# Sample-wise rounds four apart, layer weights in the place of gathered rows, early rounds summed one by one

**Profile.** How to read it: one execution, slowest core, us unless ns; L and a number is a source line. 1 busy time by engine, 2 the same in 40 slices (tenths; PEclk the granted TensorE clock), 3 DMA queues, 4 the chain that set the end, 5 groups by cost and what they waited for, 6 DMA issues and landing times.

```text
span 469.7 us, 9786 instructions
## 1 busy us (share of the span) xinstructions
PE 428.6 (91%) x2880; PEld 232.6 (50%) x2880; DVE 326.2 (69%) x333; ACT 332.7 (71%) x2600; POOL 242.7 (52%) x261
## 2 busy tenths in 40 slices
PE   0277999979999998989999999999999999999997
PEld 0144455545655545445654455555645555544432
DVE  2156888867878886878788788888887779730011
ACT  2228798899658997999389989994889699701101
POOL 6777777777777777777777777773000000000000
PEclk9999999998999999989999999999999999999999
DMA  4444444112223211111111111111000000000000
GB/s 161 118 117 147 131 124 123 27 26 50 50 58 87 49 29 28 29 26 27 29 27 27 29 26 30 28 28 17 1 2 1 1 2 1 1 2 0 0 0 0
DMA packets 12214, 19.52 MB, mean 42 GB/s; under 512 B 5089, under 2 KB 5217, under 8 KB 12162
## 3 DMA queue, kind: packets, MB, share of 16 engines
q0 software_dynamic: 8192, 8.40, 9.7%
q1 hardware_dynamic: 3682, 10.36, 6.9%
q10 hardware_dynamic: 288, 0.13, 0.2%
HBM read 18.88 MB, written 0.00 MB: 40 GB/s over the span
## 4 chain that ended last, share of the span: by engine, by line
PE 70%; ACT 10%; issue 7%; DVE 7%; POOL 5%; DMA 1%; DVEq 0%; ACTq 0%; POOLq 0%
PE t_ps L530 26%; PE z_ps L549 17%; PE t_ps L518 10%; ACT prod_nat L416 8%; POOL x_nat L353 5%; PE t_ps L602 4%; DVE prod L473 4%; PE t_ps L615 3%; PE xt_ps L499 3%; PE t_ps L532 2%; PE z_ps L560 2%; DVE prod_nat L457 2%; ACT x_junk L385 2%; PE xt_ps L602 2%; DVE x L444 1%
## 5 line engine op out<-in xcount | busy, mean ns | idle before, releaser
L353 POOL DMA_INDIRECT x_nat<-in_tbl,ids_all x256 | 242.2, 946 | 78.9 <-issue 75.3
L416 ACT ACTIVATE prod_nat<-prod_nat 128x64 f32<-128x64 f32 x1024 | 244.7, 240 | 15.0 <-DVE prod_nat L457 14.7
L473 DVE TENSOR_TENSOR prod<-t_ps,x 128x1024 f32<-128x1024 f32 x176 | 206.2, 1214 | 19.6 <-PE t_ps L532 17.3
L530 PE MATMUL t_ps<-x,k_sb 64*128 64x256 f32 x768 | 197.9, 396 | 12.1 <-DVE prod_nat L457 4.5
L416 ACT ACTIVATION_READ_ACCUMULATOR prod_nat<-prod_nat 128x1 f32 x1024 | 191.0, 187 | 0.0
L532 PE MATMUL t_ps<-x,k_sb 64*128 64x256 f32 x704 | 183.3, 397 | 0.0
L530 PEld LDWEIGHTS t_ps<-x,k_sb 64*128 64x128 f32 x768 | 138.3, 190 | 62.4 <-issue 47.6
L532 PEld LDWEIGHTS t_ps<-x,k_sb 64*128 64x128 f32 x704 | 125.9, 190 | 0.0
L457 DVE TENSOR_TENSOR prod_nat<-t_ps,x_nat 128x1024 f32<-128x1024 f32 x64 | 77.0, 1216 | 21.9 <-PE t_ps L518 14.0
L549 PE MATMUL z_ps<-prod,select 128*32 128x512 f32 x768 | 89.0, 596 | 0.0
L385 ACT ACTIVATE x_junk<-x_nat 128x64 f32<-128x64 f32 x256 | 61.4, 241 | 24.2 <-DMA x_nat<-in_tbl,ids_all 24.1
(11 more groups left out here) (41 smaller groups left out, 142.5 us busy)
## 6 DMA issues: line engine op xcount, KB each, us to landing
k_sb<-in_kmat SPq DMA_DIRECT2D x16, 512.0 KB, 3.4
x_nat<-in_tbl,ids_all POOLq DMA_INDIRECT x256, 2.5
w_sb<-in_w SPq DMA_DIRECT2D x4, 256.0 KB
w_sb<-in_w SPq DMA_DIRECT2D x1, 512.0 KB
w_sb<-in_w SPq DMA_DIRECT2D x2, 128.0 KB
z_sb<-in_dense_t SPq DMA_DIRECT2D x2, 64.0 KB
ids_all<-in_ids ACTq DMA_DIRECT2D x1, 96.0 KB, 4.0
ids_all<-in_ids ACTq DMA_DIRECT2D x1, 32.0 KB, 1.6
```

Source lines behind the costliest of these rows:

```text
L353: nc.gpsimd.indirect_dma_start(x_nat[:, b % X_BLOCKS, c, D * f:D * f + D], None, tables[f], bass.IndirectOffsetOnAxis(ap=ids_all[:, at:at ...
L416: last = nc.scalar.activation(part, part, COPY, accum_out=z_nat[:, gen % 2, c, k % SUB, row:row + 1])
L473: last = nc.vector.tensor_tensor(dst[:, :, at:at + n, :], src[:, :, at:at + n, :], xj, ALU.mult)
L530: nc.tensor.matmul(t_ps[:, s % T_SLOTS, j * W:j * W + W], k_sb[0:D, at], x2_of(b)[0:D, a, :], start=True, stop=True)
```

**Old kernel.**

| what | value |
|---|---|
| time, median of 3 runs | 470.15 us |
| the profiled execution's own time, and its span | 471.75 us, 469.7 us |
| TensorE matmuls busy | 428.6 us, 91% of the span |
| VectorE busy | 326.2 us, 69% |
| ScalarE busy | 332.7 us, 71% |
| GpSimd busy | 242.7 us, 52% |
| bytes moved by DMA | 19.52 MB |
| chain that ended last, largest shares | TensorE 70%, ScalarE 10%, issue 7%, VectorE 7%, GpSimd 5% |

**Computes.**

```python
e = jnp.stack([tbl_0[ids[:, 0]], ..., tbl_31[ids[:, 31]]], axis=1)   # 1024 x 32 x 64
z = jnp.sum(e, axis=-1)                                             # 1024 x 32
outer = jnp.einsum('bpd,pde,bpe->bp', e[:, II, :], kernels, e[:, JJ, :])   # 496 pairs i < j
h = jnp.concatenate([z, outer, dense_ctx], axis=1)                  # 1024 x 544
h = jnp.maximum(h @ W_top1 + b_top1, 0.0)                           # 544 x 512
h = jnp.maximum(h @ W_top2 + b_top2, 0.0)                           # 512 x 256
y = h @ W_top3
```

**Patch.** Three constants of the schedule differ, the layer weights lose their own buffers and are loaded into the space of the gathered rows of the third block (block number 2), one slot is added to `prod_nat` and two to `prod`, and the first six transposed rounds get batches of their own that may be issued where the plan has TensorE waiting for a pair.

```diff
-NAT_ROUNDS = [2, 6, 9, 13, 16, 20, 23, 26]
+NAT_ROUNDS = [2, 6, 10, 13, 18, 22, 26, 30]
...
-    P_SLOTS = 8
-    NAT_SLOTS = 2
+    P_SLOTS = 10
+    NAT_SLOTS = 3
...
+    EARLY_LAG, EARLY_ROUNDS = 1, 6
...
-        w1_sb = sb("w1_sb", [PART, Z_TILES, H1])
-        w2_sb = sb("w2_sb", [PART, N1, H2])
...
+        W_BLOCK = BLOCKS - 2
+        w_all = x_nat[:, W_BLOCK % X_BLOCKS, :, :].rearrange("p c n -> p (c n)")
+        w1_sb = w_all[:, 0:Z_TILES * H1].rearrange("p (t n) -> p t n", n=H1)
+        w2_sb = w_all[:, Z_TILES * H1:Z_TILES * H1 + N1 * H2].rearrange("p (k n) -> p k n", n=H2)
...
-        BATCHES = []
+        BATCHES = [[g] for g in T_ROUNDS[:EARLY_ROUNDS]]
         for gen in range(ALL_GENS):
-            here = [g for g in T_ROUNDS if g // ROUNDS_A_Z == gen]
+            here = [g for g in T_ROUNDS[EARLY_ROUNDS:] if g // ROUNDS_A_Z == gen]
             BATCHES += [here[k:k + A_BATCH] for k in range(0, len(here), A_BATCH)]
...
+            elif batches < EARLY_ROUNDS and units - EARLY_LAG >= A_ROUND * (BATCHES[batches][-1] + 1):
+
+                sum_batch()
             else:
                 now = max(now, FIRST + EVERY * (pairs + 1))
+        plan += [("reduce", s) for s in NAT_SUPERS[reduced:]]
         plan.append(("layer 1", 0))
...
-            for zt in range(LAST_Z):
-                pair_gathered(NF + 4 + 2 * zt)
-                sp.dma_start(w1_sb[:, zt, :], w1[:, zt]).then_inc(s_w, 16)
-            pair_gathered(NF + 4 + 2 * LAST_Z)
+            sp.wait_ge(s_prod, (W_BLOCK + 1) * S)
+            sp.wait_ge(s_xt, (W_BLOCK + 1) * NF)
+            sp.wait_ge(s_xsum, (W_BLOCK + 1) * NF)
+            sp.dma_start(w1_sb[:, 0:LAST_Z, :], w1[:, 0:LAST_Z]).then_inc(s_w, 16)
...
-                    pe.wait_ge(s_w, 16 * (LAST_Z + 3))
+                    pe.wait_ge(s_w, 64)
```

More of the change, by code:

```diff
@@ L248, in build @@
             sum_batch()
-        assert reduced == len(NAT_SUPERS) and summed == BLOCKS
+        assert summed == BLOCKS
         z_order = []
@@ L317, in _ @@
             sp.dma_start(w3_sb[:, :], w3).then_inc(s_small, 16)
-            for zt in range(LAST_Z):
-                pair_gathered(NF + 4 + 2 * zt)
-                sp.dma_start(w1_sb[:, zt, :], w1[:, zt]).then_inc(s_w, 16)
-            pair_gathered(NF + 4 + 2 * LAST_Z)
+            sp.wait_ge(s_prod, (W_BLOCK + 1) * S)
+            sp.wait_ge(s_xt, (W_BLOCK + 1) * NF)
+            sp.wait_ge(s_xsum, (W_BLOCK + 1) * NF)
+            sp.dma_start(w1_sb[:, 0:LAST_Z, :], w1[:, 0:LAST_Z]).then_inc(s_w, 16)
             sp.dma_start(w1_sb[0:D, LAST_Z, :], w1[0:D, LAST_Z]).then_inc(s_w, 16)
             sp.dma_start(w1_sb[D:PART, LAST_Z, :], w1[0:D, LAST_Z]).then_inc(s_w, 16)
-            sp.dma_start(w2_sb[:, :, :].rearrange("p (t k) n -> p t (k n)", t=2), w2).then_inc(s_w, 16)
+            sp.dma_start(w2_sb.rearrange("p (t k) n -> p t (k n)", t=2), w2).then_inc(s_w, 16)
             sp.wait_ge(s_hact, evicted(len(LAYERS) - 1)[0])
```

**Outcome.** Run time went up by 2.3%.

The changed kernel takes 481.74 us (median of 6 runs, 478.75 to 483.24), the kernel before 470.18 us in the runs beside it. The ratio is 1.0231, 95% interval 1.0199 to 1.0263: the change makes the kernel 2.3% slower.

The account below looks back on a forecast made before the run. TensorE was taken to bound the kernel from about 39 us on, after waiting for gathered rows. Sum: 470.15 - 3.5 (early sums) - 4.5 (buffer waits) - 1.5 (clock) = 460.7 us, range 454.5 to 467.

Parts of the forecast that it names:

- the check of round 30's deadline: End of a block: round 30's reductions on ScalarE end before the last sums at 429 us, so no cost.
- the strongest way to slower: Block's end: rounds 26 and 30 leave ScalarE behind, sums wait 1 to 2 us per generation; 474 us, chance of slower 0.06.
- Waits for the buffer: Sample-wise rounds: even spacing and a third buffer remove 4.5 of 7.7 us of TensorE's waits for prod_nat and z_sb copy.
- Clock: Two stretches with those TensorE waits, at granted clock 0.97 against 1.00 beside them: 1.5 us comes back.
- Early sums: Early rounds: first six selector sums issued singly, about four falling into gather waits; gain 3 to 4 us, taken as 3.5.
- Late weights and more `prod` slots: Weights loaded after third block's products end near 329 us, used at 414, cost nothing; two more product slots remove no wait.

**Why the prediction was wrong.**

It forecast 460.7 us and a gain; measured were 481.74 us and a loss of 2.3%.

**The main cause** is a wait of TensorE at the end of a generation, in three of the eight generations, 9.8 us in all, for ScalarE to finish the reductions of round 30. Round 30 is the last but one before the sums. ScalarE starts its reductions late, because it works its queue in order and a copy into a buffer with one slot (`x_other`) stands ahead of them, blocked until TensorE has read the slot; at the end of the first block a finished product stood 1.7 us behind it. With a second slot for that copy, the instructions and their order unchanged, the kernel took 467.82 us and the waits shrank to 1.1 us. With the last sample-wise round moved from 30 to 28 the waits went, at 467.35 us, and the copy was not blocked any more either; with all eight rounds at their old places the kernel took 465.37 us. Between the changed kernel and the one with the second slot the profiled spans differ by 11.6 us. Of these 9.8 - 1.1 = 8.7 us are waits. The clock, at 0.986 and 0.993 on average, is worth about 6.7 - 3.3 = 3.4 us more, an estimate by (1 - clock) times the span; the two together are 0.5 us too much.

**The step that failed** is the check of round 30's deadline. The prediction said that its reductions end before the last sums, at 429 us, and looked at the end of the last block alone. There it held: in the changed kernel the reductions ended at 428.9 us and the sums they feed began at 441.4 us, since the first layer's matmuls stand in between and the copy ahead of them was not blocked. In the three blocks before it nothing stands there but a few steps and three rounds of sums. The prediction did name this way to a loss, as the strongest way to slower, at 1 to 2 us in each of eight generations and 474 us, but gave it a chance of 0.06. It came in three generations, with 3.1 to 3.4 us each, and the lower clock on top. The blocked copy was not in it: the kernel before already had it, 11.7 us of ScalarE's waits in three generations, and it cost nothing there because no reduction stood behind it.

**This step is not the whole miss.** With the second slot for the copy the kernel took 467.82 us, still 7.1 us above the forecast and a gain of 0.5% only. The terms below say where these went. Rounds four apart are no gain over the old places either: with the old places, and all else of the change, the kernel took 465.37 us, 2.5 us less than four apart with the copy freed. The waits that the spacing adds are about as long: 1.1 us for the reductions, 0.8 us once for the sums of the pairs and 0.4 us more for the `z_sb` copy. The kernel before less the waits that went, plus these, gives 470.3 - 4.5 + 2.3 = 468.1 us, an estimate close to the 467.82 measured.

**Waits for the buffer, 4.5 us expected.** The mechanism held: the 4.5 us of TensorE's waits for `prod_nat` went. The prediction gave both causes as one term. They are two, and each takes the waits away by itself. With the old places and two slots the waits were 4.7 us and the kernel took 471.79 us; with the old places and three slots they were 0.3 us and it took 465.37 us; with rounds four apart, two slots and the second slot for the blocked copy VectorE had no wait for ScalarE's reductions and it took 468.63 us. The 3.2 us of waits for the `z_sb` copy, which the prediction counted among the 7.7 us of which most would go, did not; they were 3.7 us.

**Clock, 1.5 us expected back.** It went the other way: over its six runs the changed kernel had a mean clock of 0.979 to 0.989, over 16 runs the kernel before had 0.993 to 1.000. The new waits of 3.1 to 3.4 us came where those for `prod_nat` had been at most 2.0 us. The term was also as large as it could be. The two low stretches of the kernel before stand in the profiled execution, at 0.993; five of its 16 runs had 1.000 and took 468.7 to 469.1 us, about 1.4 us under their median of 470.3. With the waits for the reductions gone (last round at 28) the clock was 0.993 to 0.996, so none of it came back: the low stretches behind the `prod_nat` waits were gone from its profile, and one behind the early sums had come.

**Early sums, 3.5 us expected.** They gave nothing that could be measured: 479.66 us without them and 481.74 us with them, with overlapping intervals. Two rounds and not four fell into the gather waits, and TensorE then waited 2.17 us where a copy stood behind two products in VectorE's queue, with the mean clock at 0.83 in the 10 us around it and at 1.00 without the early sums. TensorE's idle time up to 60 us fell by 2.7 us, and 2.4 us of it came back up to 84 us. The term counted what moves into the gather waits and nothing for the new order behind them.

**Late weights and more `prod` slots, 0 us expected.** No run speaks against it. With the old places and two `prod_nat` slots, but late weights, ten `prod` slots and early sums, the ratio to the kernel before was 1.0014, interval 0.9981 to 1.0047. This is the three together; that a loss of one and a gain of another cancel is not excluded.

**What to carry to other kernels.**

When work of an engine is moved later in time, look at what stands ahead of it in that engine's queue, not only at the engine's busy share: ScalarE was busy 70% of the span and still 3 us late. A single-slot buffer whose writer shares a queue with urgent work is a lock on all of that queue. It costs nothing while nothing urgent stands behind it (11.7 us of such waits in the kernel before), and becomes a loss when a change of the order puts something there; one more slot was worth 2.9% here (467.82 us for 481.74). Check the deadline of moved work in every repetition of the loop, since the last one may have slack that the others lack.

**What the runs showed of the hardware that was not expected.**

A short standstill of TensorE cost more than its own length. Behind the wait of 3.09 us at the end of the first block the granted clock was 0.50 for the two microseconds from 138 us, and eight matmuls took 2.07 us that take 1.09 us at the full clock. The waits of 3.4 us show that this does not follow each time: in the window from 220 to 245 us, which holds one of them, the mean clock was 1.00, and in that from 325 to 350 us, which holds another, 0.93. Without the early sums all three of these waits were followed by a lower clock (0.83 from 130 to 150 us, 0.91 from 230 to 250 us, 0.83 from 330 to 350 us). A shorter wait did it too: behind the 2.17 us at 62 us the mean from 60 to 70 us was 0.83, in five of the six profiles with the early sums, and 1.00 in the sixth. What decides between them was not tried.

The changed kernel has four such drops, between 60 and 70, 90 and 110, 130 and 140 and 330 and 350 us, each worth about 1.7 us by (1 - clock) times the length, an estimate. With the second slot for the copy the first two stay, and the two that lay behind waits for the reductions are gone. Without the early sums two of the three drops were worth about 3.4 us each.

The row of the granted clock misses the start. From 20 to 31 us it says 1.00 in both kernels, but the 64x256 product matmuls start 0.43 us apart there and 0.21 us apart later. This is the same before and after, so no comparison here hangs on it.
